# A windowed transformer stack: the root's reciprocal on one column, the sine product in one operation, and a new order of calls

### Which function is being tuned?

```python


# x: (16, 512, 128) float32
x = x + global_attention(layer_norm(x))      # 16 heads of 64, ALiBi
y = layernorm(x)
for l in range(2):                           # windowed stack: 8 heads of 64, window 64
    h = shift_token(y)
    q, k, v = split(h @ wqkv[l])             # heads of 64
    q, k = l2norm(q) * qs[l], l2norm(k) * ks[l]
    q = q * cos * scale + rotate_half(q) * sin * scale
    k = k * cos / scale + rotate_half(k) * sin / scale
    y = y + local_attention(q, k, v) @ wo[l] # softmax over the window and the one before
    h = norm(shift_token(y))                 # then affine with lg, lb
    a, g = split(h @ w1[l] + b1[l])
    y = y + (a * gelu(g)) @ w2[l] + b2[l]
x = x + y
```

### What does the change do?

The inverse root's last factor is formed on one column where it was formed on four, with a constant 0.25 in the work tile that the product before it takes in. The sine product of a unit's queries (or keys) is one operation with the two halves of a head read in reverse order, where it was two operations on a half each. The calls of all five engines stand in a new order; two of VectorE's stretches and two of TensorE's are shown. The first pass of the old loop is written out, and the loop runs over three pairs (`range(3, 6)`) instead of four.

```diff
         return dve.tensor_scalar(work[:, :, 0].bitcast(I32), work[:, :, 1].bitcast(I32), -0.5, RSQRT_GUESS,
                                  ALU.mult, ALU.add)
     if i == 2:
-        return dve.tensor_reduce(work[:, :, 3], work[:, :, 0:2], AX.X, ALU.mult)
+        return dve.tensor_reduce(work[:, :, 4], work[:, :, 0:2], AX.X, ALU.mult)
     if i == 3:
-        return dve.reciprocal(work[:, :, 3], work[:, :, 3])
+        return dve.reciprocal(work[:, :, 4], work[:, :, 4])
     if i == 4:
-        return dve.tensor_reduce(work[:, :, 2], work[:, :, 0:4:3], AX.X, ALU.add)
+        return dve.tensor_reduce(work[:, :, 2], work[:, :, 0:5:4], AX.X, ALU.add)
     if i == 5:
-        return dve.tensor_reduce(work[:, :, 7], work[:, :, 1:3], AX.X, ALU.mult)
+        return dve.tensor_reduce(work[:, :, 6], work[:, :, 1:4], AX.X, ALU.mult)
     if i == 6:
-        return dve.reciprocal(work[:, :, 3:7], work[:, :, 7:8].broadcast_to([P, work.shape[1], 4]))
-    return dve.tensor_reduce(rn, work[:, :, 2:7], AX.X, ALU.add)
+        return dve.reciprocal(work[:, :, 6], work[:, :, 6])
+    return dve.tensor_reduce(rn, work[:, :, 2:7:4], AX.X, ALU.add)
 
 
 class StackNorm(NamedTuple):
...
             turn_tokens(0)
+            keep_busy(7, s_ps[:, 0, :])
+            project_queries(0)
+            keep_busy(14, s_ps[:, 0, :])
+            turn_tokens(1, hT_split, 2)
+            project_keys(0)
             keep_busy(6, s_ps[:, 0, :])
-            project_queries(0)
-            project_keys(0)
-            keep_busy(18, s_ps[:, 0, :])
             project_values(0, q_sined, 1)
-            turn_tokens(1, hT_split, 2)
-            keep_busy(5, s_ps[:, 0, :])
+            project_queries(1, v_copied, 1)
             turn_tokens(2, hT_split, 4)
-            project_queries(1, v_copied, 1)
             project_keys(1, k_sined, 1)
-            keep_busy(5, s_ps[:, 0, :])
+            keep_busy(6, s_ps[:, 0, :])
             turn_queries(0, q_sined, 2)
...
             scores(U - 3, biased_done, 104)
-            keep_busy(3, o_ps[:], hT_split, 32)
+            down(M - 4, hid_ready, 14)
             turn_queries(U - 2, q_sined, 16)
-            project_keys(U - 1, kT_ready, 14)
+            keep_busy(2, o_ps[:], hT_split, 32)
+            project_values(U - 1, qT_ready, 15)
+            turn_probs(U - 3, 0, pt_copied, 26)
+            turn_keys(U - 2, k_sined, 16)
             mix(U - 4, hT_split, 32)
-            keep_busy(2, pt_ps[:], pt_copied, 26)
-            turn_probs(U - 3, 0, pt_copied, 26)
-            keep_busy(2, s_ps[:, 0, :], biased_done, 112)
-            turn_keys(U - 2, k_sined, 16)
-            project_values(U - 1, qT_ready, 15)
             scores(U - 2, biased_done, 112)
+            project_out(U - 4, mlp_added, 5)
             turn_probs(U - 3, 1, pt_copied, 27)
-            down(M - 4, hid_ready, 14)
-            mix(U - 3, oT_ready, 13)
             turn_queries(U - 1, v_copied, 16)
             turn_keys(U - 1, kT_ready, 15)
-            project_out(U - 4, mlp_added, 5)
+            mix(U - 3, oT_ready, 13)
+            turn_probs(U - 2, 0, pt_copied, 28)
+            scores(U - 1, biased_done, 120)
             turn_normed(M - 3, hid_ready, 15)
-            scores(U - 1, biased_done, 120)
             project_out(U - 3, h_added, 13)
-            turn_probs(U - 2, 0, pt_copied, 28)
+            turn_probs(U - 2, 1, pt_copied, 29)
             hidden(M - 3, 0)
-            turn_probs(U - 2, 1, pt_copied, 29)
+            mix(U - 2, oT_ready, 14)
+            turn_probs(U - 1, 0, pt_copied, 30)
+            project_out(U - 2, h_added, 14)
+            turn_probs(U - 1, 1, pt_copied, 31)
             hidden(M - 3, 1, qT_ready, 16)
-            turn_probs(U - 1, 0, pt_copied, 30)
-            mix(U - 2, oT_ready, 14)
-            turn_probs(U - 1, 1, pt_copied, 31)
-            project_out(U - 2, h_added, 14)
             mix(U - 1, oT_ready, 15)
             hidden(M - 3, 2, kT_ready, 16)
             project_out(U - 1, h_added, 15)
             turn_normed(M - 2, hid_ready, 16)
             shift_rows(oT_ready, 16)
             hidden(M - 2, 0)
+            hidden(M - 2, 1, hid_ready, 17)
             down(M - 3, biased_done, 128)
-            hidden(M - 2, 1, hid_ready, 17)
             turn_normed(M - 1, hid_ready, 19)
             hidden(M - 2, 2, hid_ready, 18)
             hidden(M - 1, 0)
...
 
             nc.vector.memset(ss[:], 1e-24).then_inc(floors_set, 1)
             nc.vector.memset(mv[:], EPS).then_inc(floors_set, 1)
+            nc.vector.memset(root[:, :, 3], 0.25).then_inc(floors_set, 1)
+
+            def later_norm(n):
+                if not 0 <= n < NORM_STEPS:
+                    return
+                stack_norm(nc, dve, norm, X, H, NB - 1, n)
 
             def split_tokens(n):
                 if not 0 < n < U:
@@ -1798,12 +1842,11 @@
 
                     dve.wait_ge(rotated, n - 1)
                 of, to = heads(source), heads(sin[:, n % 2])
-                for half in range(2):
-                    a, z = half * (DH // 2), (1 - half) * (DH // 2)
-                    ins = nc.vector.tensor_tensor(
-                        to[:, :, a:a + DH // 2], of[:, :, z:z + DH // 2],
-                        layers[l].rope[:, j, 2 + c:3 + c, a:a + DH // 2].broadcast_to([P, FH, DH // 2]), ALU.mult)
-                ins.then_inc(sined, 1)
+                halves = [(ap[:].rearrange("p h (a d) -> p h a d", a=2)) for ap in (to, of)]
+                nc.vector.tensor_tensor(
+                    halves[0], halves[1][:, :, ::-1, :],
+                    layers[l].rope[:, j, 2 + c:3 + c, :].rearrange("p o (a d) -> p o a d", a=2)
+                    .broadcast_to([P, FH, 2, DH // 2]), ALU.mult).then_inc(sined, 1)
 
             def sine_queries(n):
                 if not 0 <= n < U:
...
             split(0)
 
-            for i in range(NORM_STEPS):
-                stack_norm(nc, dve, norm, X, H, NB - 1, i)
             dve.wait_ge(zeroed_tokens, 3)
-            dve.wait_ge(floors_set, 2)
-
+            dve.wait_ge(floors_set, 3)
+
+            later_norm(0)
+            later_norm(1)
+            later_norm(2)
+            later_norm(3)
+            later_norm(4)
+            later_norm(5)
+            later_norm(6)
+            later_norm(7)
+            later_norm(8)
+            later_norm(9)
+            later_norm(10)
+            later_norm(11)
+            later_norm(12)
+            later_norm(13)
+            split_tokens(1)
+            sum_queries(0)
             sine_queries(0)
-            sum_queries(0)
             sum_keys(0)
-            sine_keys(0)
             invert_norms(0, 0)
-            split_tokens(1)
             invert_norms(0, 1)
             invert_norms(0, 2)
+            sine_keys(0)
             invert_norms(0, 3)
             invert_norms(0, 4)
             invert_norms(0, 5)
             invert_norms(0, 6)
             invert_norms(0, 7)
+            sum_queries(1)
             sine_queries(1)
             scale_keys(0)
             sine_keys(1)
-            sum_queries(1)
             sum_keys(1)
             invert_norms(1, 0)
             invert_norms(1, 1)
@@ -1982,210 +2037,254 @@
             invert_norms(1, 3)
...
+            for K in range(3, 6):
                 invert_norms(2 * K, 4)
+                invert_norms(2 * K, 5)
                 gated(K - 3, 0)
+                invert_norms(2 * K, 6)
                 gated(K - 3, 1)
-                invert_norms(2 * K, 5)
-                invert_norms(2 * K, 6)
                 take_probs(2 * K - 2, 1)
                 invert_norms(2 * K, 7)
+                scale_keys(2 * K)
                 gated(K - 3, 2)
+                sine_queries(2 * K + 1)
                 bias(2 * K - 1, 0)
-                sine_queries(2 * K + 1)
+                sine_keys(2 * K + 1)
                 bias(2 * K - 1, 1)
-                scale_keys(2 * K)
+                add_mlp(K - 3)
                 invert_sums(2 * K - 1, 0)
                 sum_queries(2 * K + 1)
-                sine_keys(2 * K + 1)
-                add_mlp(K - 3)
                 sum_keys(2 * K + 1)
                 statistics(K - 2)
                 invert_norms(2 * K + 1, 0)
+                invert_norms(2 * K + 1, 1)
+                invert_norms(2 * K + 1, 2)
                 invert_sums(2 * K - 1, 1)
-                invert_norms(2 * K + 1, 1)
+                invert_norms(2 * K + 1, 3)
                 take_probs(2 * K - 1, 0)
-                invert_norms(2 * K + 1, 2)
                 split_tokens(2 * K + 2)
-                invert_norms(2 * K + 1, 3)
                 invert_norms(2 * K + 1, 4)
                 bias(2 * K, 0)
                 invert_norms(2 * K + 1, 5)
                 take_probs(2 * K - 1, 1)
                 invert_norms(2 * K + 1, 6)
-                add_attention(2 * K - 2)
                 invert_norms(2 * K + 1, 7)
+                bias(2 * K, 1)
+                normalise(K - 2)
                 invert_sums(2 * K, 0)
```

(211 more changed lines are left out.)

278 lines of the change are left out of this document (130 added, 148 removed).

### What does the profiler show before the change?

One profiled execution on the slowest core, in us unless ns is written; L12 is line 12 of the kernel. 1 busy time (PEld: TensorE's weight loads), 2 busy tenths in 40 slices (PEclk: granted clock), 3 DMA queues, 4 the chain that ended last, 5 costly groups with the idle time before them and its releaser, 6 DMA issues. The chain is left out here.

```text
span 443.4 us, 10052 instructions; the slowest of 8 cores (440.8 to 443.4 us)
## 1 busy us (share of the span) xinstructions
PE 406.1 (92%) x3260; PEld 284.5 (64%) x3260; DVE 346.7 (78%) x1211; ACT 311.0 (70%) x840; POOL 159.6 (36%) x157
## 2 busy tenths in 40 slices
PE   0899989999999999999999798998989898999996
PEld 0355666666666657765557465776777777777875
DVE  4377867777877677668982499999999999999874
ACT  1496856767866667567862138888989898999752
POOL 0740015000000000000000159998776868788630
PEclk9999999999999999999999999999999999999999
DMA  6303312222100111011100011110201020202001
GB/s 176 108 1 84 74 12 62 62 60 56 38 28 11 40 49 49 2 48 50 48 26 0 26 24 26 27 37 3 60 6 35 7 57 8 53 8 67 21 24 37
DMA packets 21747, 17.83 MB, mean 40 GB/s; under 512 B 11028, under 2 KB 16064, under 8 KB 21696
## 3 DMA queue, kind: packets, MB, share of 16 engines
q1 hardware_dynamic: 21696, 17.19, 15.3%
HBM read 11.94 MB, written 0.59 MB: 28 GB/s over the span
## 5 line engine op out<-in xcount | busy, mean ns | idle before, releaser
L584 DVE CUSTOM_DVE_ANT_0 biased<-sc_ps,dist 128x512 f32<-128x512 f32 x128 | 83.8, 683 | 17.3 <-PE sc_ps L307 17.2
L495 ACT ACTIVATE prob<-biased,negmax 128x512 f32<-128x512 f32 x128 | 91.4, 719 | 2.8 <-DVE negmax L584 2.8
L525 ACT ACTIVATE PT<-pt_ps 128x512 f32<-128x512 f32 x64 | 37.9, 592 | 58.9 <-PE pt_ps L323 55.5
L323 PE MATMUL pt_ps<-ident,prob 128*128 128x128 f32 x512 | 68.5, 275 | 2.2 <-DVE PT L632 1.3
L323 PEld LDWEIGHTS pt_ps<-ident,prob 128*128 128x128 f32 x512 | 58.0, 140 | 15.0 <-issue 4.7
L632 DVE COPY PT<-pt_ps 128x512 f32<-128x512 f32 x64 | 44.0, 688 | 27.0 <-PE pt_ps L323 25.1
L969 POOL MEMSET w_kT<- 128x512 f32 x1 | 0.5, 526 | 177.3 <-POOLq L188 177.3
L344 PE MATMUL o_ps<-PT,V 128*64 128x512 f32 x256 | 59.9, 601 | 1.2 <-DVE PT L632 0.8
L1574 ACT ACTIVATE w_prob<-w_biased,w_negmax 128x128 f32<-128x128 f32 x128 | 49.9, 397 | 10.1 <-DVE w_negmax L1784 10.1
L1024 POOL TENSOR_TENSOR w_prob<-w_prob,w_rinv 128x512 f32<-128x512 f32 x32 | 36.0, 1127 | 19.1 <-DVE w_rinv L1793 19.1
L344 PEld LDWEIGHTS o_ps<-PT,V 128*64 128x64 f32 x256 | 16.4, 136 | 32.5 <-issue 21.0
(11 more groups left out here) (213 smaller groups left out, 977.9 us busy)
## 6 DMA issues: line engine op xcount, KB each, us to landing
Rs<-r_rows SPq DMA_DIRECT2D x32, 128.0 KB, 3.0
w_V_even<-w_V SPq DMA_DIRECT2D x28, 128.0 KB, 2.3
r_rows<-rinvT SPq DMA_DIRECT2D x64, 1.0 KB
l_rope<-in_c_rope_dram SPq DMA_DIRECT2D x2, 512.0 KB, 5.2
xnT<-in_L_ffn_wqkv_dram SPq DMA_DIRECT2D x3, 256.0 KB, 3.1
spare_third<-in_L_ffn_wqkv_dram SPq DMA_DIRECT2D x3, 256.0 KB, 3.1
l_w<-in_L_ffn_w_dram SPq DMA_DIRECT2D x2, 341.0 KB
X<-in_x_dram SPq DMA_DIRECT2D x2, 256.0 KB, 4.0
```

The source lines that it names most:

```text
L323: ins = nc.tensor.transpose(pt_ps[:, h, q * P:(q + 1) * P], prob[:, g % 2, NT * h + q, k * P:(k + 1) * P], ident[:])
L495: nc.scalar.activation(prob[:, g % 2, i, :], biased[:, n % BIASED, :], ACT.Exp, bias=negmax[:, n % 16:n % 16 + 1], scale=-1.0, accum_out=s ...
L525: nc.scalar.activation(PT[:, 0, n % PTN, :], pt_ps[:, 0, :], ACT.Copy).then_inc(pt_copied[0], 1)
L584: nc.vector.tensor_tensor_reduce(out=biased[:, n % BIASED, :], in0=sc_ps[:, n % SC_BANKS, :], in1=dist[:, c:c + S], scale=slope(head), sca ...
```

### What were the times without the change?

| | before |
|---|---|
| median of 3 runs (lowest to highest) | 446.78 us (444.94 to 447.68) |
| the profiled execution: time | 445.24 us |
| the profiled execution: span, slowest of 8 cores (all cores) | 443.4 us (440.8 to 443.4) |
| busy share of the span: TensorE, VectorE, ScalarE, GpSimd | 92%, 78%, 70%, 36% |
| windowed stack in the trace | from 253.4 us to the end |

### What was expected?

VectorE's stream was taken to set the steady two-unit pass, with TensorE 6% behind. From 446.8 us, 4.3 came off for the passes and 0.3 for ramp and tail together, giving about 442.2 us, range 437.5 to 447.0.

### Did it help?

The kernel now needs 0.79% less time.

| | before | after |
|---|---|---|
| median of 5 runs (lowest to highest) | 446.78 us (444.91 to 447.68) | 442.34 us (441.79 to 442.92) |
| ratio after/before, with its 95% interval | | 0.9921 [0.9901, 0.9941] |
| the profiled execution: time | 445.24 us | 442.66 us |
| its span, slowest of 8 cores (all cores) | 443.4 us (440.8 to 443.4) | 440.8 us (437.7 to 440.8) |
| busy share: TensorE, VectorE, ScalarE, GpSimd | 92%, 78%, 70%, 36% | 91%, 77%, 71%, 37% |

A forecast was written before the change was run, and what follows sets the result against it.

The forecast's parts named there:

- Faster by over 1%: Whole kernel: the outcome given chance 0.52, against 0.37 for within 1% and 0.11 for slower by over 1%.
- VectorE's stream sets the pass, so what it saves the pass saves: Steady two-unit passes: VectorE, busy 19.54 of 20 us, sets the pass; shorter operations take 0.9 us off each.
- The new order costs 0.2 to 0.3 us per pass, for more root steps stand next to each other: VectorE in steady passes: more adjacent dependent root steps, 0.1 us each, cost 0.2 to 0.3, leaving net 0.6 to 0.7.
- 6.5 passes of 21.54 us: Windowed stack, about 265 to 405 us: the net saving per pass repeats over 6.5 passes, about 4.3 us in all.
- Start and ramp cost 0.5 to 1: Ramp: second sequence's norm ahead of everything, first sine product also behind the second unit's split; charged 0.5 to 1 us.
- The tail gains 1: Tail, called TensorE's chain: its new order was taken at minus 1 us.
- The way to the other side: Each pass: VectorE waits on TensorE, ScalarE or GpSimd, say 1.4 us, ending at 452; slower by over 1% had 0.11.

### Why was the prediction nearly right in its time, and wrong in its steps?

The forecast was 442.2 us, and 442.34 was measured. That closeness is in part luck: the sum behind it holds errors that cancel. It took 4.6 us off the windowed stack, 4.3 of them in its steady passes; the stack lost 3.66 us on the slowest core (3.13 by the median of the cores). The other 0.8 us of the 4.44 by which the median time fell are not found in the stack, and outside it the change does nothing. "Faster by over 1%", which was held the likeliest, did not come.

**The main cause.** About half of the gain per two-unit pass (0.37 of 0.79 us) comes from where one operation stands: the norm of a pair of units, two VectorE operations ahead of the MLP. It was held up by GpSimd and held up TensorE in turn. Undisturbed it takes 0.59 us; beside GpSimd's scaling of the queries it took 1.65, a wait that does not look like one, as VectorE's record says busy throughout; and TensorE, which transposes its result next, stood up to 1.34 us per pass for it. In the full change VectorE does the norm behind the bias of the scores, where it takes 0.77, TensorE transposes it behind the next value projection, and no longer waits for it.

The Trainium skill, "SBUF — State Buffer", section "Who interferes with whom", states that VectorE in its 2-port modes, or with two operands in SBUF beside a GpSimd instruction that reads SBUF, contends with GpSimd for a pair of ports that whoever comes first holds for its whole instruction. The trace agrees with the holding: 1.65 against 0.59 us for the norm, and 1.79 against 0.68 for a product of two SBUF tiles. Who comes first is not always to be read from the recorded starts: the norm's second operation is recorded from 330.84, 0.07 us ahead of GpSimd's scaling, and was still the one held up, for 1.20 us against 0.34.

Neither part of the change brings the gain alone: the two new operations (the reciprocal on one column, the sine product in one operation) in the old order gave a ratio of 0.9967, the new order with the old operations 1.0147, both together 0.9921. The pass, from one score product to that of two units later, fell from 21.54 to 20.75 us, by 0.79. The operations alone took 0.20 off it. The norm moved behind the bias on VectorE took 0.08 more, and its transposition moved behind the next output and value projections on TensorE another 0.29; there the norm itself still took 1.38 us, and what was gained is that TensorE no longer stood for it. All the rest of the new order is 0.22. From the other end, the full change with only VectorE's norm and its neighbours put back in their old places has a pass of 21.17 us, 0.42 longer, on cores with a steady clock: the norm took 1.33 us again, and TensorE stood up to 0.7 us for the sine product behind it. Over the whole middle of the stack, from the score product of unit 4 to that of unit 15, the fall is 3.26 us (112.38 to 109.12): 1.01 by the operations, 1.50 by the two moves, 0.75 by the rest.

**"VectorE's stream sets the pass, so what it saves the pass saves": this step failed.** The operations were sized well (0.9 us per pass forecast; the reciprocals save 0.65 and the sines 0.3, together 0.95). But VectorE's 98% of busy time held 1.06 us of waiting for GpSimd in each pass. With the operations alone VectorE came to the norm earlier, the norm grew from 1.65 to 1.85 us and again ended with GpSimd's scaling; the pass lost 0.20 us, not 0.9, and the kernel 1.5 us (446.39 to 444.89). With the norm moved on VectorE alone, VectorE had 1.25 of 20 us idle and the pass was still 21.26: then TensorE's list, which stood for the norm, was the limit.

**"The new order costs 0.2 to 0.3 us per pass, for more root steps stand next to each other": wrong in sign.** The new order made the pass shorter, by 0.49 with the old operations (21.54 to 21.05) and by 0.59 with the new ones (21.34 to 20.75). The forecast weighed only the gaps between VectorE's own steps, and not which GpSimd operation runs beside which VectorE operation, nor which engine stands for the result.

**"6.5 passes of 21.54 us": too many.** Before the change two units took 17.1 and 18.3 us in the ramp (up to unit 4), 21.4 to 21.6 from unit 4 to unit 10, and 21.2 and 20.4 behind that. Only the three passes from unit 4 to unit 10 have the gain of 0.79, together 2.36 us, and the stretch from unit 10 to unit 15 adds 0.90: 3.3 us in place of 4.3. In the ramp the chain of waits after the change runs mostly through GpSimd's products (two thirds of it), which the change does not shorten. Chain of waits of the kernel after, in the ramp (start, us, engine, tile, line):

```profile
275.87 1.28 POOL w_q_cos L992
277.15 0.94 POOL w_prob L1028
...
279.57 1.28 POOL w_k_cos L992
280.85 0.55 POOL w_q_raw L1007
282.05 1.28 POOL w_k_raw L1007
283.33 1.00 POOL w_q_raw L1021
```

**"Start and ramp cost 0.5 to 1": too much.** The start, with the norm of the second sequence ahead of the first unit, became 0.30 us longer, and the ramp 0.44 shorter. With the operations alone the ramp was 1.2 us longer; the new order took that back. Which of its moves did was not tried.

**"The tail gains 1": not seen.** From unit 15 to the end it is 23.40 us against 23.66 on the slowest core, and 23.80 against 23.66 by the median of the cores.

**The way to the other side, VectorE waiting 1.4 us more per pass and 452 us,** came about in its time only, when the new order ran with the old operations: 452.28 us. VectorE did wait, with its scaling of the keys beside GpSimd (1.79 against 0.68 us), but in the start, the ramp and the stretch behind unit 10, while its pass was shorter than before; and some 1.4 us of the loss in the ramp are 3.4 us of TensorE at half its clock. In the full change the scaling of the first unit starts 0.31 us ahead of GpSimd's product, with the old operations 0.02 us behind it. With the short reciprocal and the old sine product the new order took 443.03 us, so it is the long reciprocal that the order does not bear.

Left open: why the rest of the order gives 0.22 us per pass beyond the moved norm, and what of it shortens the ramp. One candidate was not tried by itself: with the norm moved on both engines in the old order TensorE's output projection waits 1.3 us for ScalarE's copy of the mixed heads, and in the full change, where it stands behind other work, it does not. The transposition moved on TensorE alone was not run either.

### What carries over to other kernels?

Compare an operation's time in the stretch with its own shortest time before calling its engine the limit: the norm's two operations showed 1.65 us of busy time for 0.59 of work, and with shorter operations ahead of them they showed 1.85. Then move the two ends together, the producer out of the neighbour's way and its consumer behind other work: moving the producer alone brought 0.08 us per pass, the consumer as well 0.29 more (the consumer alone was not run). An order and the lengths of its operations belong together; the same order gave a ratio of 0.9921 with short operations and 1.0147 with long ones.

### What did the runs show of the hardware?

- A reciprocal on VectorE costs by the element far more than a copy: 16, 64 and 72 elements per partition took 0.255, 0.55 and 0.596 us, which comes to (0.596 - 0.255)/56 = 6.1 ns for each further one, where a 512-element copy out of PSUM takes 0.63 us in all. Four equal columns of it, added up, became one by a factor 0.25 ahead of the reciprocal, worth 0.3 us each time.
- Even an operation on 16 integers waits for GpSimd: a root step took 1.28 us beside a GpSimd product that had begun 0.02 us before it, and mostly 0.15 to 0.3 us elsewhere. The Trainium skill, "SBUF — State Buffer", section "Who interferes with whom", puts it as "Issue order, not op shape, decides who blocks." The trace agrees: the operation that was held up is the smallest of the root, and it started 0.02 us behind GpSimd's.
- With the norm put back to its old place in the new order, TensorE was busy for 2.29 of 4 us and its granted clock was then 0.50 for 3 us (1.2 GHz in place of 2.4) on one core, while another core of the same execution, with the same 2.29 of 4 us, kept 1.00. With the full change TensorE was busy for 2.91 of 4 us over that stretch and the clock stayed at 1.00. One such dip made three passes 1.6 us longer (65.1 against 63.5).
